# Layer 0 of a two-layer cross-attention kernel: side work moved from the two transpose banks to two projection banks

### Which function is being tuned?

```python
def _gqa_forward(x, ctx, mask, Wq, bq, Wk, bk, Wv, bv, Wo, bo, gamma, beta):   # L0
    q = x @ Wq + bq; k = ctx @ Wk + bk; v = ctx @ Wv + bv
    q = q.reshape(b, l, KVH, GROUPS, HD).transpose(0, 2, 3, 1, 4)    # KVH 8, GROUPS 4, HD 16
    k = k.reshape(b, s, KVH, HD).transpose(0, 2, 1, 3)
    v = v.reshape(b, s, KVH, HD).transpose(0, 2, 1, 3)
    scores = jnp.einsum('bkgld,bksd->bkgls', q, k) * scale
    attn = jax.nn.softmax(scores + mask[:, :, None, :, :], axis=-1)
    out = jnp.einsum('bkgls,bksd->bkgld', attn, v)
    out = out.transpose(0, 3, 1, 2, 4).reshape(b, l, H) @ Wo + bo
    return layer_norm(out + x) * gamma + beta
...
# L1: twice res + cross_attention(layer_norm(x), ctx), then x + gelu(h @ w_fc1) @ w_fc2
```

### What was edited?

The weights of the heads keep the two `tp` banks to themselves: step n uses `tp[n % 2]`. The transposes of fours and of batches, and the late keys and queries, use `pj[0]` and `pj[1]` in turn, in the order of a list `AUX`, with semaphores of their own (`aux_ready`, `aux_mid`, `aux_free`). The stores of late keys and queries wait on `aux_free`. Two filler semaphore increments on engines (one of TensorE, one of VectorE) go. The work of each engine and its order stay.

```diff
-L0_UNIT = {("k", 2): 0, ("k", 3): 1, ("q", 1): 3, ("q", 2): 4, ("q", 3): 6}
-L0_PAD = {("k", 2): 1, ("k", 3): 2, ("q", 1): 1, ("q", 2): 2, ("q", 3): 3}
 L0_AT = {1: ("k", 2), 9: ("k", 3), 15: ("q", 1), 47: ("q", 2), 79: ("q", 3)}
...
-TP_ORDER = []
+AUX = []
 for n in range(NT):
-    TP_ORDER.append(("probs", n))
-    if n >= 10 and n % 4 == 2:
-        TP_ORDER.append(("four", (n - 10) // 4))
-    if n >= 16 and n % 8 == 0:
-        TP_ORDER.append(("batch", (n - 16) // 8))
+    AUX += [L0_AT[n]] if n in L0_AT else []
+    AUX += [("four", (n - 10) // 4)] if n >= 10 and n % 4 == 2 else []
+    AUX += [("batch", (n - 16) // 8)] if n >= 16 and n % 8 == 0 else []
+AUX += [("batch", NT // 8 - 2), ("four", NQUAD - 2), ("four", NQUAD - 1), ("batch", NT // 8 - 1)]
+NAUX = 2
...
-        o_banks = (o_ps, pj[PJ - 1])
+        o_banks, aux = (o_ps, pj[PJ - 1]), pj[0:NAUX]
...
                 def transpose0(n):
-                    unit = TP_UNIT["probs", n]
                     pe.wait_ge(exp_ready, sc0 + n + 1 + SCR)
-                    pe.wait_ge(tp_free, tp0 + unit + 1)
+                    pe.wait_ge(tp_free, tp0 + n + 1)
                     for s in range(SC):
-                        last = transpose(tp[unit % TP][0:KC, s * L:(s + 1) * L],
+                        last = transpose(tp[n % TP][0:KC, s * L:(s + 1) * L],
                                          probs[0:L, n % 4, s * KC:(s + 1) * KC], L)
                     last.then_inc(tp_ready, 1)
...
                 def four_transpose0(u):
-                    unit = TP_UNIT["four", u]
+                    unit = AUX_UNIT["four", u]
                     pe.wait_ge(o_mid, o0 + u + 1)
-                    pe.wait_ge(tp_free, tp0 + unit + 1)
-                    pe.sem_inc(pe_passed, 1)
+                    pe.wait_ge(aux_free, aux0 + unit + 1)
                     for h in range(4):
-                        last = transpose(tp[unit % TP][0:L, V0 * h:V0 * h + V0], o_t[:, h * L:(h + 1) * L], V0)
-                    last.then_inc(tp_ready, 1)
+                        last = transpose(aux[unit % NAUX][0:L, V0 * h:V0 * h + V0], o_t[:, h * L:(h + 1) * L], V0)
+                    last.then_inc(aux_ready, 1)
...
                 def out_transpose0(i):
-                    unit = TP_UNIT["batch", i]
+                    unit = AUX_UNIT["batch", i]
                     pe.wait_ge(o_nat_ready, hf * C0 * HB + i + 1)
-                    pe.wait_ge(tp_free, tp0 + unit + 1)
-                    transpose(tp[unit % TP][:, 0:L],
-                              o_nat[0:L, :, :].rearrange("p h d -> p (h d)"), L).then_inc(tp_ready, 1)
+                    pe.wait_ge(aux_free, aux0 + unit + 1)
+                    transpose(aux[unit % NAUX][:, 0:L],
+                              o_nat[0:L, :, :].rearrange("p h d -> p (h d)"), L).then_inc(aux_ready, 1)
```

More of the change, by code:

```diff
@@ L124 @@
 MID_GU = len(GM[0][0])
-L0_UNIT = {("k", 2): 0, ("k", 3): 1, ("q", 1): 3, ("q", 2): 4, ("q", 3): 6}
-L0_PAD = {("k", 2): 1, ("k", 3): 2, ("q", 1): 1, ("q", 2): 2, ("q", 3): 3}
-L0_MID = places(L0_UNIT)
 L0_AT = {1: ("k", 2), 9: ("k", 3), 15: ("q", 1), 47: ("q", 2), 79: ("q", 3)}
@@ L138 @@
     at["l0"], mid["l0"] = at["pre"] + padded(len(PRE[half])), mid["pre"] + len(PRE[half])
-    at["w0"], mid["w0"] = at["l0"] + 9, mid["l0"] + len(L0_UNIT)
+    at["w0"], mid["w0"] = at["l0"], mid["l0"]
     pj_at, mid_at = at["w0"] + padded(HB), mid["w0"]
@@ L155 @@
 SC_H = SC_A + NG * SC_GU
-TP_ORDER = []
+AUX = []
 for n in range(NT):
-    TP_ORDER.append(("probs", n))
-    if n >= 10 and n % 4 == 2:
-        TP_ORDER.append(("four", (n - 10) // 4))
-    if n >= 16 and n % 8 == 0:
-        TP_ORDER.append(("batch", (n - 16) // 8))
[L165 to L171, removed]
+    AUX += [L0_AT[n]] if n in L0_AT else []
[3 more added lines that the diff above has]
+NAUX = 2
+AUX_UNIT = places(AUX)
+AUX_MID = places([name for name in AUX if name[0] != "four"])
+AUX_H, AUX_MID_H = len(AUX), len(AUX_MID)
+TP_A = TM_A = NT
+TP_H = TM_H = NT + NG * SC_GU
 O_H = NQUAD
@@ L316, in xattn_program @@
         o_ready, o_mid = sem("o_ready"), sem("o_mid")
+        aux_ready, aux_mid, aux_free = sem("aux_ready"), sem("aux_mid"), sem("aux_free")
         max_ready, exp_ready = sem("max_ready"), sem("exp_ready")
@@ L386, in store_nat @@
                     sp.dma_start(nat_dram[half * HB + b], stage[b % 2].bitcast(F32)).then_inc(nat_out[b % 2], 16)
+                pre = PRE[hf]
                 def load_q(ag):
@@ L392, in load_k, with store_keys0 @@
                     load_rows(base + RAW_A + ag * RAW_GU, wk, ag // G1 * D, ag % G1 * GW)
-                def store_keys0(b, freed):
-                    sp.wait_ge(pj_free, freed + PJ)
+                def store_keys0(b, split, n):
+                    sp.wait_ge(split, n)
                     for r in range(2):
@@ L409, in load_keys0, with store_queries0 @@
                                  k_dram[hf, b, 2 * c:2 * c + 2].rearrange("g r e d n -> (g r e d) n")).then_inc(k0_in[b], 16)
-                def store_queries0(c, freed):
-                    sp.wait_ge(pj_free, freed + PJ)
+                def store_queries0(c, split, n):
+                    sp.wait_ge(split, n)
                     for r in range(2):
@@ L424, in load_queries0, with pre_split, aux_split @@
                                  q_dram[hf, c, 4 * kv:4 * kv + 4].rearrange("j r e d t -> (r e d) j t")).then_inc(q0_in[kv], 16)
-                def l0_freed(name):
-                    return at["l0"] + L0_UNIT[name] + L0_PAD[name]
+                def pre_split(*name):
+                    return pj_free, at["pre"] + pre[name] + 1 + PJ
+                def aux_split(*name):
+                    return aux_free, hf * AUX_H + AUX_UNIT[name] + 1 + NAUX
                 def load_row(n, w, c):
                     load(n + c, w[c * P:(c + 1) * P, 0:GW], (1, GW))
-                pre = PRE[hf]
                 def pre_freed(*name):
@@ L461, in _ @@
                     load_mask()
-                store_keys0(0, pre_freed("k", 0))
+                store_keys0(0, *pre_split("k", 0))
                 if hf == 0:
                     store_nat(0, 1, pre_freed("n", 1, SC - 1))
-                    store_keys0(1, pre_freed("k", 1))
+                    store_keys0(1, *pre_split("k", 1))
                     load_keys0(0, 0)
                     load_keys0(0, 1)
-                    store_queries0(0, pre_freed("q", 0))
+                    store_queries0(0, *pre_split("q", 0))
                     load_queries0(0, 0)
@@ L483, in _ @@
                     load_queries0(0, 1)
-                    store_keys0(1, pre_freed("k", 1))
+                    store_keys0(1, *pre_split("k", 1))
                     load_keys0(0, 1)
                 for b in (2, 3):
-                    store_keys0(b, l0_freed(("k", b)))
+                    store_keys0(b, *aux_split("k", b))
                     load_keys0(0, b)
@@ L490, in _ @@
                 for c in range(1, C0):
-                    store_queries0(c, l0_freed(("q", c)))
+                    store_queries0(c, *aux_split("q", c))
                     load_keys0(c, 2)
@@ L703, in _, with keys0 @@
                 pjb = at["pre"]
-                def keys0(base, unit, b, chunks=range(DC), pad=1):
+                def keys0(b, bank, ready, free, n, chunks=range(DC)):
                     if chunks[0] == 0:
@@ L708, in keys0 @@
                             pe.wait_ge(ctx_ready, b + 1)
-                        pe.wait_ge(pj_free, base + unit + 1)
+                        pe.wait_ge(free, n)
                         if b == 0:
@@ L712, in keys0, with queries0 @@
                     for c in chunks:
-                        last = three(pj[unit % PJ][:, 0:SK], [f[:, c * P:(c + 1) * P] for f in wk0_parts],
+                        last = three(bank[:, 0:SK], [f[:, c * P:(c + 1) * P] for f in wk0_parts],
                                      (ctx_hi[:, c, b, :], ctx_lo[:, c, b, :]), c == 0, c == DC - 1)
                     if chunks[-1] == DC - 1:
-                        last.then_inc(pj_ready, pad)
-                def queries0(base, unit, k, chunks=range(DC), pad=1):
+                        last.then_inc(ready, 1)
+                def queries0(k, bank, ready, free, n, chunks=range(DC)):
                     if chunks[0] == 0:
-                        pe.wait_ge(pj_free, base + unit + 1)
+                        pe.wait_ge(free, n)
                     for c in chunks:
@@ L725, in queries0 @@
                             pe.sem_inc(pe_passed, 1)
-                        last = three(pj[unit % PJ][:, 0:T], [w["b"][:, c, k * P:(k + 1) * P] for w in (w_hi, w_lo)],
+                        last = three(bank[:, 0:T], [w["b"][:, c, k * P:(k + 1) * P] for w in (w_hi, w_lo)],
                                      (h_hi[:, c, :], h_lo[:, c, :]), c == 0, c == DC - 1)
                     if chunks[-1] == DC - 1:
-                        last.then_inc(pj_ready, pad)
+                        last.then_inc(ready, 1)
```

(77 more changed lines are left out.)

### What did one profiled run look like?

How to read it: one execution, slowest core, us unless ns; L and a number is a source line. 1 busy time by engine, 2 the same in 40 slices (tenths; PEclk the granted TensorE clock), 3 DMA queues, 4 the chain that set the end, 5 groups by cost and what they waited for, 6 DMA issues and landing times. The chain is left out here.

```text
span 2625.8 us, 36925 instructions
## 1 busy us (share of the span) xinstructions
PE 2360.4 (90%) x13176; PEld 2093.7 (80%) x13176; DVE 1515.2 (58%) x3426; ACT 1001.8 (38%) x2271; POOL 696.2 (27%) x734
## 2 busy tenths in 40 slices
PE   5688699999999999998968876999999999999988
PEld 4555598989989899997756556989899898999977
DVE  4677655555565555556537767555555755555564
ACT  2577242333334233333217762333324333332420
POOL 4021114131331413223541112132231413224045
PEclk8899799999999999999989997999999999999989
DMA  5532123332322332233453221322323232232322
GB/s 185 173 103 59 45 81 113 89 97 77 109 84 82 113 97 89 83 104 120 148 157 99 78 63 52 97 89 85 102 81 105 93 97 89 86 101 86 100 65 82
DMA packets 118891, 253.27 MB, mean 96 GB/s; under 512 B 13648, under 2 KB 37232, under 8 KB 117664
## 3 DMA queue, kind: packets, MB, share of 16 engines
q1 hardware_dynamic: 76504, 140.73, 17.6%
q10 hardware_dynamic: 42208, 110.18, 13.7%
HBM read 222.40 MB, written 31.22 MB: 97 GB/s over the span
## 5 line engine op out<-in xcount | busy, mean ns | idle before, releaser
L652 PE MATMUL pj<-ctx_hi,wk_hi 128*128 128x376 f32 x1088 | 381.9, 351 | 35.8 <-DVE xacc L1372 20.2
L653 PE MATMUL pj<-ctx_lo,wk_hi 128*128 128x376 f32 x1088 | 374.8, 344 | 0.0
L654 PE MATMUL pj<-ctx_hi,wk_lo 128*128 128x376 f32 x1088 | 373.0, 343 | 0.0
L657 PEld LDWEIGHTS tp<-ident,probs 112*125 112x125 f32 (+1 forms) x1536 | 204.0, 170 | 151.8 <-ACT probs L1117 73.3
L1321 DVE TENSOR_TENSOR rr<-pj,rr 128x448 fp32r<-128x448 f32 (+1 forms) x280 | 174.4, 628 | 250.8 <-ACT rr L1011 250.8
L576 POOL TENSOR_SCALAR wk_hi<-raw 128x512 fp32r<-128x512 f32 (+1 forms) x84 | 53.1, 632 | 998.7 <-DMA raw<-in_wk 841.6
L657 PE MATMUL tp<-ident,probs 112*125 112x112 f32 (+1 forms) x1536 | 238.9, 276 | 82.5 <-DVE probs L1603 39.0
L1323 DVE SCALAR_TENSOR_TENSOR k_lo<-pj,cur,k_hi 128x375 fp32r<-128x375 f32 x256 | 155.0, 606 | 248.5 <-ACT k_hi L1013 246.9
L652 PE MATMUL pj<-pt_hi,nat 125*128 125x448 f32 x768 | 287.2, 374 | 6.8 <-issue 5.8
L1013 ACT ACTIVATE k_hi<-pj,cur 128x375 fp32r<-128x375 f32 x256 | 146.5, 572 | 358.5 <-PE pj L654 351.2
L654 PE MATMUL pj<-pt_hi,nat 125*128 125x448 f32 x768 | 282.7, 368 | 0.0
(11 more groups left out here) (172 smaller groups left out, 5354.9 us busy)
## 6 DMA issues: line engine op xcount, KB each, us to landing
nat<-nat_scratch ACTq DMA_DIRECT2D x256, 384.0 KB, 3.7
raw<-in_wk SPq DMA_DIRECT2D x72, 256.0 KB, 3.7
raw<-in_wq SPq DMA_DIRECT2D x72, 256.0 KB, 3.2
raw<-in_wo SPq DMA_DIRECT2D x72, 256.0 KB, 2.6
raw<-in_wv SPq DMA_DIRECT2D x64, 256.0 KB, 3.3
raw<-in_w SPq DMA_DIRECT2D x64, 256.0 KB, 2.9
nat_scratch<-rr SPq DMA_DIRECT2D x8, 1536.0 KB, 7.1
queries_scratch<-rr SPq DMA_DIRECT2D x32, 224.0 KB
```

The source lines that it names most:

```text
L652: nc.tensor.matmul(dst, l_hi, r_hi, start=first, stop=False)
L653: nc.tensor.matmul(dst, l_hi, r_lo, start=False, stop=False)
L654: return nc.tensor.matmul(dst, l_lo, r_hi, start=False, stop=last)
L657: return nc.tensor.transpose(dst, src, ident[0:parts, 0:parts])
```

### What were the times without the change?

| | before |
|---|---|
| median of 3 runs | 2627.43 us (2623.31 to 2627.93) |
| the profiled execution, its own time | 2627.61 us |
| its span | 2625.8 us |
| mean granted TensorE clock | 0.963 |
| PE busy | 2360.4 us (90%) |
| DVE (VectorE) busy | 1515.2 us (58%) |
| ACT (ScalarE) busy | 1001.8 us (38%) |
| POOL (GpSimd) busy | 696.2 us (27%) |

### Did it help?

The edit saved 2.6% of the run time.

The changed kernel takes 2559.99 us (median, 2556.51 to 2564.49) against 2627.68 us for the kernel before in the same comparison: 67.7 us less, ratio 0.9739 with a 95% interval of 0.9714 to 0.9763. The time lies inside the range of the prediction; the forecast gain of 49 us was too small by 19 us.

A forecast was written before the change was run, and what follows sets the result against it. The prediction took the rotation of two tp banks to bound L0's loops. Of 73.8 us of waits, 25 us (10, 10 and 5) would stay, so 49 us off gives 2578 us, 2554 to 2608 in 8 of 10 cases.

The forecast's parts named there:

- What bounded the loop: L0's two loops: no engine full, 1.44 us a step; the rotation of the two tp banks sets the pace.
- The sum over fours and batches: Both loops: 96 fours and batches at about 0.75 us each, 72 us of the 73.8 us maxima waited for scores.
- The rest of 25 us that was to stay: L0's loops: of the 73.8 us of waits, 25 us were to remain, leaving 49 us off.
- late queries and keys: L0's loops: keys and queries still add TensorE work to 32 steps, about 10 us left.
- queries that land late: Six changes of heads: next queries take 5.0 us to land, a wait of about 1 us each, 5 us.
- VectorE's own work comes close: L0's loops: steps near 1.15 us approach VectorE's work with sums and scaling; with fours' output-copy wait, about 10 us left.
- VectorE's work taken as fixed: L0's loops: the forecast gain, 73.8 - 25 = 49 us, was taken from the maxima's waits for scores only.
- The strongest way to the other side: Fours and batches, behind ScalarE's copies and late queries in two shared banks, stall TensorE as before: 2632 us; no separate chance.

The follow-up runs named there:

- two kinds: Changed kernel with the next head's wait for the low copy just made put back only behind fours, 2591.61 us, or only behind batches, 2589.8 us.

### Why was the prediction right, and by how much it fell short?

**What bounded the loop: right.** The prediction held that no engine was full in L0's loop and that the rotation of two PSUM banks set the pace: behind a four (the transposes back of four heads' outputs) or a batch (those of a batch's outputs), the next head's transposes waited for VectorE's low copy of the head just transposed instead of the one before it. The main cause of the measured gain is this wait. In the changed kernel, putting it back at 44 steps of a half, by one constant in one wait and nothing else, took the time from 2559.99 to 2608.1 us, 48.1 of the 67.7 us gained. Putting back every wait of the old rotation brought 2614.2 us, so all waits together are 54 us. The rest came back with the two filler semaphore increments that went with the change: with all waits and the fillers put back, the kernel took 2628.45 us against 2628.21 us before, ratio 0.9996 (0.9975 to 1.0018). That kernel has 64 semaphore instructions on TensorE that the kernel before has not, so the last 14.3 us may not all be the price that the fillers had in the kernel before.

**The sum over fours and batches: right in total, wrong in its parts.** The prediction multiplied 96 fours and batches by 0.75 us and found nearly the 73.8 us that VectorE's maxima waited for scores. Those waits are the right quantity: they fell to 18.0 us, by 55.8 us. But 8 of the 96 stand at the end of the loops, where no head's transposes come behind them, so there are 88 links; and the 0.75 us held more than the link. The link alone costs 0.55 us (48.1 us for 88 of them), and part of each wait was the filler's 0.15 us between the scores and the maximum. That 96 times 0.75 us comes so near to 73.8 us is in part luck.

**The rest of 25 us that was to stay: two terms right, one too large.** What stayed is 18.0 us of waits for scores. The prediction left 10 us for late queries and keys: the maxima at those steps waited 10.0 us in the changed kernel. It left 5 us for queries that land late: the maxima whose scores are the first to use the queries of the next heads, at six changes of heads, waited 6.0 us. TensorE itself waited for these loads at five of the six, 0.42 to 1.60 us each, the longest here:

```profile
196.80 0.43 PE L779 MATMUL scores<-k_hi,qo 128*112 128x376 f32 x1 [1.60 <-DMA qo<-queries_scratch]
```

It left 10 us more because VectorE's own work comes close and because fours wait for the output copy: only 2.0 us of waits for scores are left for that and everything else. This is the term that was mis-sized.

**VectorE's work taken as fixed: wrong.** The sum counted waits alone. Over the same 468 instructions in each loop VectorE's busy time fell too, from 138.9 and 138.6 us to 134.7 and 133.8 us, because neighbouring instructions overlap more when neither waits. With the waits between neighbouring heads put back, and no filler, it was 139.8 and 139.5 us. So 9.0 us of the gain stand outside the forecast sum.

**The fillers: missed.** The prediction gave no term to the two removed increments. They do next to nothing where few maxima wait (3.6 us put back alone, not resolved from nothing), and 14.3 us where 99 to 140 maxima wait, as 0.15 us is added to each wait that is real. As the kernel before is the one with the waits, their cost belonged in the sum.

**The strongest way to the other side: it did not come.** The prediction feared that fours and batches, in banks of their own and shared with late keys and queries, would stall TensorE as long as before, at 2632 us. With the old waits and fillers put back while the new banks stayed, the kernel was as slow as before within the interval; the new places neither cost nor gave anything that this interval, some 6 us either way, can show.

**The clock as a rival.** The granted TensorE clock of the first loop rose from 0.91 to 0.96. It is not the main cause: with all old waits and fillers back the first loop was granted 0.95 and still took 179.8 us from first to last maximum, against 151.0 us at 0.96 in the changed kernel. But it goes along with a part. In that kernel the second loop was granted 0.93 and took 185.2 us. Among executions with the same mean clock of 0.965 the kernel before took 2622.32 to 2624.87 us and the changed kernel 2557.09 to 2564.49 us, some 60 us less instead of 67.7. The remaining 8 us or so go with a clock that was lower in most executions of the kernel before; whether the old waits lowered it was not tested.

In the changed kernel the loop is near the work of its engines: in the second loop TensorE is busy 91%, VectorE 89% and ScalarE 88% of 149.0 us, where it was 81%, 77% and 74% of 180.0 us. The Trainium skill (Perfetto Trace Analysis, Optimization Strategy) says that the same gap, repeating on an engine that should be saturated, can mean too little PSUM for the next tile. By that rule this trace agrees: three steps of every eight took 2.03, 2.09 and 2.07 us against about 1.0 us for the others, and they fell to 1.42, 1.16 and 1.55 us when the two banks had one kind of user. No bank was added; the same ones were divided in another way.

### What carries over to other kernels?

When rare users share a short ring of buffers with a frequent one, every rare user in between moves the frequent one a place closer to its own predecessor: with two banks, the distance falls from two to one, and the run-ahead is gone. Look at the time between neighbours by their place in the pattern; steps that are twice as long right behind each rare user show it, and a wait put back by one constant tests it. Links that repeat need not add up: two kinds worth 31.6 and 29.8 us alone were worth 48.1 us together, though the second figure scatters by several us.

### What did the runs show of the hardware?

A semaphore increment that stands alone between a wait and VectorE's maximum costs 0.15 us, each time the wait is real: from scores to maximum 0.04 us pass without it and 0.19 us with it. In the loops with many waits 256 increments of VectorE and 64 of TensorE made 14.3 us, in the loops with few waits 3.6 us, which is within the noise. An increment need not be an instruction more: TensorE's added none where it could ride on a semaphore instruction that waited already (1541 of them with and without it), and 64 where it could not. The Trainium skill (Perfetto Trace Analysis, Per-engine timelines) has an instruction of the sequencer wait before the next one is fetched, while a VectorE instruction waits in a queue of its own behind the decoder; the traces agree with that order, as the gap is short when the maximum itself carries the wait. And an engine's busy time isn't fixed by its instructions: for the same 468 instructions of the second loop VectorE was busy 133.8 us where they mostly followed without waits, and 139.5 us where the waits between neighbouring heads were put back. The durations added up to 165.9 and 167.2 us, so most of the difference is overlap.
